# An LSTM step's output gates: first half summed early, second half in one column that the tanh reads with the sum as bias

### What is the reference?

```python
def step(carry, xp):                     # xp = x2n[t] @ W_ih.T + b_ih + b_hh
    h, c = carry
    gates = xp + h @ W_hh.T              # 4 x 256
    i, f, g, o = jnp.split(gates, 4, axis=-1)
    c = sigmoid(f) * c + sigmoid(i) * tanh(g)
    h = sigmoid(o) * tanh(c)
    return (h, c), h
```

### What does the change do?

The three gates i, f and g of both halves keep three columns each; one PSUM bank for each half holds both blocks (`gi`), and VectorE clears the next block's columns with memsets in place of a first matmul that starts a bank anew. Both output gates leave the groups. The part that comes from the state's half 0 and from the input is kept in three columns (`ge`) and summed by VectorE into `zo`. The part that comes from the state's half 1 is accumulated in a single column (`gl`), with one matmul for each pair of parts, six instead of three. The tanh reads that column from PSUM with `zo` as its bias. The order of the matmuls, of ScalarE's functions and of the state's parts is new, and the projection is spread over four steps of five, behind waits for the sums. The rest of the diff (outside the LSTM) puts the semaphores of four set-up masks into one and uses an existing helper for two memsets.

```diff
...
-            zi = [bank[6][:, 0:4], bank[7][:, 0:3]]
-            tc = [bank[6][:, 4:5], bank[7][:, 4:5]]
-            zo = sb("zo", [128, 1], F32, st)
-            gates = sb("gates", [128, KD, 8], F32, st)
-            og1 = sb("og1", [128, 1], F32, st)
-            og = [gates[:, 0, 6:7], og1[:]]
+            zi = [bank[6 + k][:, 0:3] for k in range(KD)]
+            tc = [bank[6 + k][:, 4:5] for k in range(KD)]
+            gates = sb("gates", [128, KD, 6], F32, st)
+            og, zo = sb("og", [128, KD], F32, st), sb("zo", [128, KD], F32, st)
...
-            NG_ = (4, 3)
-            gi = [[bank[2 * k + b][:, 0:B * NG_[k] * PARTS].rearrange("p (t g c) -> p t g c", t=B, c=PARTS)
-                   for b in range(2)] for k in range(KD)]
-            go = [bank[4 + b][:, 0:B * PARTS].rearrange("p (t c) -> p t c", t=B) for b in range(2)]
+            IFG = 3
+            gi = [bank[k][:, 0:2 * B * IFG * PARTS].rearrange("p (t g c) -> p t g c", g=IFG, c=PARTS) for k in range(KD)]
+            ge = [bank[2 + k][:, 0:2 * B * PARTS].rearrange("p (t c) -> p t c", c=PARTS) for k in range(KD)]
+            gl = [bank[4 + k][:, 0:1] for k in range(KD)]
...
             def projection(b):
-                for g in range(4):
-                    for m in range(KD):
-                        to = gi[m][b][:, :, g, :] if g < NG_[m] else go[b]
-                        cols = slice((KD * g + m) * 128, (KD * g + m + 1) * 128)
-                        yield to[:, :, 0:1], gbias[:, cols], ones[:].rearrange("p (t c) -> p t c", c=1), g == 0 or g == NG_[m]
-                        for p in range(PARTS):
-                            for k in range(KD):
-                                yield to[:, :, 0:PARTS - p], wih[:, p, k, cols], xs_hi[:, b, 0:PARTS - p, k, :].rearrange("p c t -> p t c"), False
+                for m, g in [(m, g) for m in range(KD) for g in range(IFG)] + [(m, IFG) for m in range(KD)]:
+                    at = slice(b * B, (b + 1) * B)
+                    to = gi[m][:, at, g, :] if g < IFG else ge[m][:, at, :]
+                    cols = slice((KD * g + m) * 128, (KD * g + m + 1) * 128)
+                    yield to[:, :, 0:1], gbias[:, cols], ones[:].rearrange("p (t c) -> p t c", c=1), False
+                    for p in range(PARTS):
+                        for k in range(KD):
+                            yield (to[:, :, 0:PARTS - p], wih[:, p, k, cols],
+                                   xs_hi[:, b, 0:PARTS - p, k, :].rearrange("p c t -> p t c"), False)
...
             def matmul(to, w, v, start):
                 return nc.tensor.matmul(to, w, v, start=start, stop=True, skip_group_check=True)
...
-                per_step = GC * (1 + PARTS * KD) // B
+                per_step = GC * (1 + PARTS * KD) // (B - 1)
...
                 def body(t, i, b, s):
...
+                    at = b * B + s
+
                     def gates_of(m, k, p):
-                        for g in range(NG_[m]):
+                        for g in range(IFG):
                             cols = slice((KD * g + m) * 128, (KD * g + m + 1) * 128)
-                            last = matmul(gi[m][b][:, s, g, 0:PARTS - p], whh[:, p, k, cols],
+                            last = matmul(gi[m][:, at, g, 0:PARTS - p], whh[:, p, k, cols],
                                           hpart[:, 0:PARTS - p, before, k], False)
                         return last
-                    def ogate(k, p):
-                        cols = slice((KD * 3 + 1) * 128, (KD * 3 + 2) * 128)
-                        return matmul(go[b][:, s, 0:PARTS - p], whh[:, p, k, cols],
-                                      hpart[:, 0:PARTS - p, before, k], False)
+                    def ogate_early(m, p):
+                        cols = slice((KD * IFG + m) * 128, (KD * IFG + m + 1) * 128)
+                        return matmul(ge[m][:, at, 0:PARTS - p], whh[:, p, 0, cols],
+                                      hpart[:, 0:PARTS - p, before, 0], False)
+
+                    def ogate_late(m):
+                        cols = slice((KD * IFG + m) * 128, (KD * IFG + m + 1) * 128)
+                        for p in range(PARTS):
+                            for c in range(PARTS - p):
+                                last = matmul(gl[m], whh[:, p, 1, cols], hpart[:, c:c + 1, before, 1], p + c == 0)
+                        return last
...
                     pe.wait_ge(h1_ready[0], t + 1)
                     gates_of(0, 0, 2)
+                    ogate_early(0, 2)
                     gates_of(1, 0, 2)
                     pe.wait_ge(h2_ready[0], t + 1)
-                    gates_of(0, 0, 1)
                     gates_of(1, 0, 1)
                     pe.wait_ge(h1_ready[1], t + 1)
+                    gates_of(1, 1, 2)
+                    gates_of(0, 0, 1)
                     gates_of(0, 1, 2)
+                    pe.wait_ge(h2_ready[1], t + 1)
+                    gates_of(0, 1, 1)
                     pe.wait_ge(h3_ready[0], t + 1)
                     gates_of(0, 0, 0)
-                    pe.wait_ge(h2_ready[1], t + 1)
-                    gates_of(0, 1, 1)
                     pe.wait_ge(h3_ready[1], t + 1)
                     gates_of(0, 1, 0).then_inc(ifg_made[0], 1)
+                    gates_of(1, 1, 1)
                     gates_of(1, 0, 0)
-                    gates_of(1, 1, 2)
-                    gates_of(1, 1, 1)
                     gates_of(1, 1, 0).then_inc(ifg_made[1], 1)
-                    for p in (2, 1, 0):
+                    ogate_early(0, 1)
+                    ogate_early(0, 0).then_inc(o_early[0], 1)
+                    ogate_late(0).then_inc(o_late[0], 1)
+                    ogate_early(1, 2)
+                    ogate_early(1, 1)
+                    ogate_early(1, 0).then_inc(o_early[1], 1)
+                    ogate_late(1).then_inc(o_late[1], 1)
+
+                    if s:
                         for k in range(KD):
-                            last = ogate(k, p)
-                    last.then_inc(o_made_, 1)
-
-                    n = per_step if s < B - 1 else len(state["ahead"])
-                    for m in state["ahead"][:n]:
-                        last = matmul(*m)
-                    state["ahead"] = state["ahead"][n:]
-                    if s == B - 1:
-                        last.then_inc(x_proj, 1)
+                            pe.wait_ge(ifg_summed[k], t + 1)
+                        if s == B - 1:
+                            for k in range(KD):
+                                pe.wait_ge(o_summed[k], t + 1)
+                        for m in state["ahead"][(s - 1) * per_step:s * per_step]:
+                            last = matmul(*m)
+                        if s == B - 1:
+                            last.then_inc(x_proj, 1)
...
                     def tanh_gates(k):
                         act.wait_ge(ifg_summed[k], t + 1)
-                        nc.scalar.activation(gates[:, k, 0:2 * NG_[k]:2], zi[k], ACT.Tanh).then_inc(ifg_act[k], 1)
-
-                    def tanh_o():
-                        act.wait_ge(o_summed, t + 1)
-                        nc.scalar.activation(og[1], zo[:], ACT.Tanh).then_inc(o_act, 1)
+                        nc.scalar.activation(gates[:, k, 0:2 * IFG:2], zi[k], ACT.Tanh).then_inc(ifg_act[k], 1)
+
+                    def tanh_o(k):
+                        act.wait_ge(o_summed[k], t + 1)
+                        act.wait_ge(o_late[k], t + 1)
+                        nc.scalar.activation(og[:, k:k + 1], gl[k], ACT.Tanh,
+                                             bias=zo[:, k:k + 1])\
+                          .then_inc(o_act[k], 1)
...
                     def tanh_cell(k):
                         act.wait_ge(c_ready[k], t + 1)
...
                     tanh_gates(0)
                     tanh_gates(1)
+                    tanh_o(0)
                     tanh_cell(0)
-                    tanh_o()
+                    tanh_o(1)
                     tanh_cell(1)
...
+                for v in (*gi, *ge):
+                    nc.vector.memset(v, 0.0)
...
                     def sum_gates(k):
                         dve.wait_ge(ifg_made[k], t + 1)
-                        nc.vector.tensor_reduce(zi[k], gi[k][b][:, s], axis=AX.X, op=ALU.add).then_inc(ifg_summed[k], 1)
-
-                    def sum_o():
-                        dve.wait_ge(o_made_, t + 1)
-                        nc.vector.tensor_reduce(zo[:], go[b][:, s], axis=AX.X, op=ALU.add).then_inc(o_summed, 1)
+                        nc.vector.tensor_reduce(zi[k], gi[k][:, at], axis=AX.X, op=ALU.add).then_inc(ifg_summed[k], 1)
+
+                    def sum_o(k):
+                        dve.wait_ge(o_early[k], t + 1)
+                        nc.vector.tensor_reduce(zo[:, k:k + 1], ge[k][:, at, :], axis=AX.X, op=ALU.add)\
+                          .then_inc(o_summed[k], 1)
...
                     def new_cell(k):
...
                     def state1(k):
+                        dve.wait_ge(o_act[k], t + 1)
```

(49 more changed lines are left out.)

### What does the profiler show before the change?

One profiled execution on the slowest core, in us unless ns is written; L12 is line 12 of the kernel. 1 busy time (PEld: TensorE's weight loads), 2 busy tenths in 40 slices (PEclk: granted clock), 3 DMA queues, 4 the chain that ended last, 5 costly groups with the idle time before them and its releaser, 6 DMA issues. The chain is left out here.

```text
span 16116.8 us, 920606 instructions
## 1 busy us (share of the span) xinstructions
PE 12572.2 (78%) x375284; PEld 11609.2 (72%) x375284; DVE 10096.2 (63%) x84131; ACT 5124.1 (32%) x32314; POOL 2029.9 (13%) x1573
## 2 busy tenths in 40 slices
PE   3444445888888888888888888888888888888887
PEld 2233334788888888888888888888888888888886
DVE  4443222566666666666666666666666666666667
ACT  1111111333333333333333333333333333333333
POOL 4887885000000000000000000000000000000000
PEclk7666767655555555555555555555555555555556
DMA  6555554200000000000000000000000000000000
GB/s 156 87 86 83 83 83 95 77 2 2 2 2 2 2 2 2 2 2 2 2 2 2 2 2 2 2 2 2 2 2 2 2 2 2 2 2 2 2 2 17
DMA packets 642553, 333.90 MB, mean 21 GB/s; under 512 B 477716, under 2 KB 593320, under 8 KB 642515
## 3 DMA queue, kind: packets, MB, share of 16 engines
q0 software_dynamic: 150048, 204.90, 8.0%
q1 hardware_dynamic: 474353, 123.29, 3.8%
q10 hardware_dynamic: 18114, 5.24, 0.1%
HBM read 159.68 MB, written 160.65 MB: 20 GB/s over the span
## 5 line engine op out<-in xcount | busy, mean ns | idle before, releaser
L1347 PE MATMUL bank<-hrest,whh 128*128 128x1 bf16 (+1 forms) x300000 | 9073.5, 166 | 1914.7 <-DVE hrest L1471 1914.7
L1347 PEld LDWEIGHTS bank<-hrest,whh 128*128 128x128 bf16 x300000 | 8549.6, 104 | 2478.9 <-DVE hrest L1471 2478.5
L1415 ACT ACTIVATE gates<-bank 128x4 f32<-128x4 f32 x12500 | 2182.2, 175 | 8140.3 <-DVE bank L1452 7251.0
L1452 DVE TENSOR_REDUCE bank<-bank 128x4 f32<-128x12 f32 x12500 | 2214.7, 177 | 3173.9 <-PE bank L1347 2290.6
L1347 PE MATMUL bank<-xsteps,wih 128*128 128x15 bf16 (+1 forms) x60048 | 2716.7, 174 | 0.0
L1460 DVE CUSTOM_DVE_ANT_1 uv<-gates 128x4 f32<-128x4 f32 x12500 | 2050.6, 164 | 447.2
L1347 PEld LDWEIGHTS bank<-xsteps,wih 128*128 128x128 bf16 x60048 | 2278.7, 103 | 0.0
L1423 ACT ACTIVATE bank<-gates 128x1 f32<-128x1 f32 x12500 | 2176.2, 174 | 128.1
L1476 DVE TENSOR_TENSOR hrest<-hrest 128x1 f32<-128x1 f32 x12500 | 1990.1, 159 | 216.2
L1481 DVE TENSOR_TENSOR hrest<-hrest 128x1 f32<-128x1 f32 x12500 | 1974.0, 158 | 217.2
L1347 PE MATMUL bank<-ones,gbias 128*128 128x5 bf16 x10008 | 1679.8, 168 | 8.2 <-DMA xsteps<-x_d 8.2
(11 more groups left out here) (168 smaller groups left out, 3315.8 us busy)
## 6 DMA issues: line engine op xcount, KB each, us to landing
acc_d<-zero SPq DMA_DIRECT2D x40, 640.0 KB, 4.8
ht<-acc_d SPq DMA_DIRECT2D x100, 224.0 KB
xsteps<-x_d SPq DMA_DIRECT2D x1252, 15.0 KB, 1.8
U<-hrest SPq DMA_DIRECT2D x1250, 5.0 KB, 1.7
x_d<-x SPq DMA_DIRECT2D x25, 750.0 KB, 3.3
rows<-xn_d,staged_i POOLq DMA_INDIRECT x782
acc_d<-sums,target POOLq DMA_INDIRECT x782, 3.8
xk<-U SPq DMA_DIRECT2D x50, 125.0 KB
```

The source lines that it names most:

```text
L1347: return nc.tensor.matmul(to, w, v, start=start, stop=True, skip_group_check=True)
L1415: nc.scalar.activation(gates[:, k, 0:2 * NG_[k]:2], zi[k], ACT.Tanh).then_inc(ifg_act[k], 1)
L1452: nc.vector.tensor_reduce(zi[k], gi[k][b][:, s], axis=AX.X, op=ALU.add).then_inc(ifg_summed[k], 1)
```

### What were the times without the change?

| | |
|---|---|
| runs of the kernel before, us | 16112.77, 16131.63, 16134.67 (median 16131.63) |
| the profiled execution: its time, its span, us | 16118.48, 16116.8 |
| TensorE: busy matmul, weight load | 12572.2 us (78%), 11609.2 us (72%) |
| VectorE, ScalarE busy | 10096.2 us (63%), 5124.1 us (32%) |
| recurrent matmuls (L1347) | 300000, 48 a step |
| projection matmuls (L1347) | 60048 and 10008 for the biases, 56 a block of 5 steps |
| granted TensorE clock, 3200 to 16000 us | 0.50 |

### What was expected?

The recurrence's 6250 serial steps of 2.04 us were taken to bound the kernel. Per step, -0.055 + 0.02 + 0.005 + 0.01 = -0.02 us, about -125 us in all: 16,005 us, predicted as 16,000, range 15,790 to 16,240.

### Faster or slower?

Change in run time: +3.6%.

The kernel takes 16711.84 us (median of four runs, 16708.28 to 16715.14), beside 16133.15 us for the kernel before: a ratio of 1.0358, 95% interval 1.0345 to 1.037. That is 578.7 us more, or 0.093 us for each of the 6250 steps. The forecast was 16,000 us.

A forecast was written before the change was run, and what follows sets the result against it.

The forecast's parts named there:

- what is added to the loop: On the recurrence's serial loop: output gate's tanh ahead of the cell's 0.02 us, clearing columns 0.005, block's last step 0.01 a step.
- The block's last step: On TensorE: 14 matmuls wait for the second output gate's sum, end near 2.08 us, delay next step perhaps 0.05 us.
- TensorE's load: On TensorE: 54 + 14 = 68 matmuls in four of five steps, 1.85 us, under the step's period.
- The early first sum: On TensorE: 28 instead of 30 matmuls ahead of the first half's gate sum, about 0.055 us off the loop.
- The third part of the state: Ends 0.60 us after TensorE's start, wanted at the 26th matmul near 0.68 us, so it should not bind.
- The memsets: On VectorE: clearing the next block's columns may cost 0.005 us a step on average.
- The tanh ahead of the cell's tanh: On ScalarE: first output gate's tanh now precedes the first cell's tanh; 0.02 us of delay allowed.
- The strongest way to the other side: On ScalarE: late output gate's tanh delays cell's tanh 0.10 us; net +0.06 us a step, 16,500 us; slower given 0.27.

### Why was the prediction wrong?

The kernel became 578.7 us slower (ratio 1.0358), where a gain of about 125 us was forecast. The main cause is a wait that the sum left out: ahead of each half's `state1` VectorE now waits for the output gate's tanh, and then for the cell's tanh.

**The step that failed: what is added to the loop.** The forecast listed the output gate's tanh on ScalarE and the memsets, and nothing on VectorE. The profile of the changed kernel has `state1` 0.27 us after the cell's tanh started, where it was 0.21 us before the change. With that one wait taken out, and nothing else changed, it was 0.20 us, and the kernel took 16332.77 us: 379 us less, which is 65% of the loss. The memset and the accumulator's read that stand ahead of `state1` on VectorE were the same in both. The wait adds no order: the cell's tanh of that half stands behind the output gate's on ScalarE, so the wait for the cell's covers both.

Why this wait costs that much stays open, but its mere presence is not enough. In the first step of every block `state1` has one more wait in both kernels, for the store of the same block in the turn before. In a turn's second block that store had been issued some 12 us earlier and lands 1.7 us after its issue, and `state1` came no later for it: 0.21 us after the start of the cell's tanh in the kernel before, and 0.19 to 0.20 us with the output gate's wait taken out, as in the steps without it. In a turn's first block it was 0.09 us late in both (0.30 and 0.29 us), but that step also begins a turn of the loop, and no run tells the two apart. The output gate's tanh, in contrast, ends only 0.07 us ahead of the cell's. That this closeness makes the cost is likely and not shown.

The Trainium skill, in Perfetto Trace Analysis, section Identifying Dependency Chains, says that an instruction that waits on several engines may have instructions of the semaphores alone put in front of it for the further conditions. Here both semaphores are ScalarE's, and the trace doesn't record such an instruction. The 0.07 us that went with the wait would fit one; the wait for the store, on a further engine, showed no such time in a turn's second block.

**The block's last step, mis-sized.** There TensorE's matmuls for the input part of the next block's output gates (the projection) wait for the second output gate's sum; the forecast allowed 0.05 us a block, 0.01 us a step. With the wait dropped and the same matmuls written to unread columns, the kernel took 188 us less, 0.15 us a block or 0.03 us a step. In one block of two the delay was near the forecast: its last step was 2.17 us, where ordinary steps are 2.11 to 2.14 us. In the other, whose last step ends a turn of the loop (two blocks, ten steps), it was 2.41 to 2.42 us: 0.19 us of idle time of TensorE's weight loads between turns came behind the late projection. In the kernel before, TensorE was idle there for 0.28 us anyway, and the state ended the wait.

**TensorE's load, right.** 54 + 14 matmuls in a step do not fill TensorE: with the wait ahead of the projection dropped and all of them kept, steps were 2.10 to 2.16 us, apart from the first of a turn of the loop, 2.20 to 2.22 us; with `state1`'s wait gone too, ordinary steps were 2.03 to 2.05 us.

**The early first sum, right.** Two matmuls fewer ahead of it were to give 0.055 us. It came 0.95 or 0.96 us after TensorE's start in most steps, instead of 1.00 or 1.01 us, so about 0.05 us. The third part of the state did not bind, as forecast: in the step shown it ended 0.61 us after TensorE's start, and the matmuls ran through.

**The memsets, nothing on the loop.** The forecast allowed 0.005 us a step without a row for it. With the output gate's wait taken out, `state1` started 0.20 us after the cell's tanh behind a memset of 45 columns and behind one of 15.

**The tanh ahead of the cell's tanh, mis-sized.** The forecast allowed 0.02 us a step. The output gate's tanh takes 258 ns with its input in PSUM and a bias read from a vector, not the 186 ns of the old one, and the cell's tanh starts 0.16 us behind its start. The distance from the first sum to the cell's tanh grew by 0.05 to 0.06 us. With that tanh left out, on top of the dropped VectorE wait, it was 0.62 us again and the kernel took 16118.56 us, another 214 us less, 0.034 us a step over all.

The Trainium skill, in ScalarE: Activation LUTs, section What ACT_TABLE_LOAD costs, gives about 93 ns for each operand read through a pointer, a base of 186 ns, and an overlap of about 93 ns between neighbours. The trace has 186 ns for the old tanh of one column, which read SBUF and had no bias vector. The new one takes 258 ns, 72 ns more, but it also reads PSUM; beside the gates' tanh, which reads three columns of PSUM without a bias vector and takes 175 ns, it is 83 ns more, somewhat less than the 93 ns. From one start to the next it is 0.16 us, which is 258 less 93 ns.

**The strongest way to the other side, the wrong one.** It was that the output gate's tanh would hold the cell's tanh back by 0.10 us. It did so by half of that, and the early sum paid for it: with both waits gone and the tanh in its place the kernel took 16103.78 us, 0.9986 of the kernel before (interval 0.9976 to 0.9995). So the gain in the order of the matmuls and the tanh's cost nearly cancel, and the two waits make the whole loss. They cost 608 us together, 41 us more than the sum of what each gave alone: with the projection's wait still in place, a shorter loop leaves the last step of a turn no shorter (2.42 to 2.46 us there, 2.41 to 2.42 us in the changed kernel).

Moving that tanh behind the first cell's doesn't help: with `state1` reading the gates of the step before so that nothing waited for it, the kernel took 16641.7 us, 309 us more than with the dropped VectorE wait alone, since the second cell's tanh then stood behind two output gates' and the second half of the state came 0.40 us after the first instead of 0.27 us.

### What carries over to other kernels?

In a loop of short dependent instructions, look at each new wait on the loop: one that is met only shortly before the next can cost as much as work (here 0.07 us, beside 0.156 us for the instruction behind it), while one met long before cost nothing here. Drop a wait that a later one already covers. A wait that holds back filler work is also paid for at the loop's end, if the idle time that hid the turn of the loop is gone. When an instruction on a serial engine is moved out of the way of one chain, look at the distance to the other chain that shares the engine.

### What did the runs show of the hardware?

- A wait for a tanh that ends 0.07 us ahead of the other awaited one put `state1` 0.07 us later (0.27 against 0.20 us behind the start of the cell's tanh).
- A wait for a store that was issued some 12 us earlier and lands 1.7 us after its issue did not make `state1` later (0.19 to 0.21 us behind the start of the cell's tanh, in the first step of a turn's second block).
- A tanh of one column read from PSUM with a bias vector took 258 ns; one of three columns read from PSUM without a bias vector took 175 ns, one of one column read from SBUF without one 186 ns.
- Between the last weight load of a turn of TensorE's loop and the first of the next, 0.19 us of idle time of its weight loads showed when the next turn's data had already come; in steps inside a turn the recurrent matmuls followed a late projection without idle time.
